# A gated-slot-attention and feed-forward layer: gates in the projections' banks, spread casts, k made token-major by TensorE

### Which function is being tuned?

```python
q = silu(x @ Wq);  k = silu(x @ Wk);  v = x @ Wv            # 4 heads of 256
f = log_sigmoid(x @ Wf) / 8;  s = 1 - exp(f)                # 4 heads of 64 slots
for t in range(T):                                          # per sequence and head
    hk = hk * exp(f_t) + k_t[:, None] * s_t[None, :]
    p  = softmax((q_t / 16) @ hk)
    hv = hv * exp(f_t)[:, None] + s_t[:, None] * v_t[None, :]
    o_t = p @ hv
o = o * rsqrt(mean(o * o) + 1e-5) * g_norm_w
x = layernorm(x + o @ Wo)
h = x @ W1 + b1
h = h + c * 0.1 * w_imag * sin(theta + 0.1 * h)             # c from theta, w_real, w_imag
y = layernorm(x + relu(h) @ W2 + b2)
```

### What was edited?

It has these parts. The gates' product of unit n+2 goes into bank 0 or 1, in the projections' numbering (table `NO`), right after the second half of v, ahead of the transposes of the output; the cumulative sum stays in bank 7. The token-major k is made by eight TensorE transposes into bank 5 and a ScalarE copy, and the DMA transposes of k go. In the first stage wk is loaded in halves, the gates of units 0 and 1 stand after q/k group 11, and their sums after groups 13 and 14; v of unit 0 moves into step 0, and wv is loaded ahead of x of unit 5. The casts of W1 and W2 to bf16 go from two in each of steps 1 to 16 to one in each of steps 3 to 12 and two in each of steps 13 to 23. Wo is staged in eight buffers instead of four, and GpSimd casts four of its eight blocks. SyncE loads a step's decay rows after the x load and the x transpose.

```diff
@@ sync
+            e.dma_start(out=IDB, in_=cidb_h.ap()).then_inc(s_id, 16)
             e.dma_start(out=TRI, in_=ctri_h.ap()).then_inc(s_const, 16)
...
-            k_transpose(0)
-            k_transpose(1)
...
             for i in range(8):
-                if i >= 4:
-                    e.wait_ge(s_wocast, i - 3)
                 hvc = 2 * HSLOT[i // 2] + i % 2
-                e.dma_start(out=XS(i % 4), in_=wo_h.ap()[hvc * 128:(hvc + 1) * 128, :]).then_inc(s_stg[i % 4], 16)
+                e.dma_start(out=WS(i), in_=wo_h.ap()[hvc * 128:(hvc + 1) * 128, :]).then_inc(s_stg[i], 16)
...
-                if n and n + 1 < NU and has_next(n + 1):
-                    k_transpose(n + 1)
                 if n and n + 1 < NU:
                     e.wait_ge(s_eb, n + 2)
                     e.dma_start(out=dec_h.ap()[n + 1:n + 2, :], in_=eb_u(n + 1, 127, 128)).then_inc(s_dec, 16)
-                    e.wait_ge(s_dec, 16 * (n + 1))
-                    load_decay(n + 1)
+                if n == 0:
+                    for m in range(4):
+                        e.wait_ge(s_wocp, m + 1)
+                        e.dma_start(out=XS(m), in_=x_ap[0, m * 128:(m + 1) * 128, :]).then_inc(s_xt[m], 16)
...
                 if n + 6 < NU:
                     e.wait_ge(s_xb[n % 2], 16 * (n // 2 + 2))
                     x_transpose(n + 6)
+                if n and n + 1 < NU:
+                    e.wait_ge(s_dec, 16 * (n + 1))
+                    load_decay(n + 1)
@@ gpsimd
+            load_half("wk", wk_h, 0, s_wk[0])
             e.dma_start(out=vb("wf", 0, 2048).rearrange("p (dc f) -> p dc f", dc=8),
                         in_=wf_h.ap().rearrange("(dc p) f -> p dc f", p=128)).then_inc(s_wf, 16)
-            load_w("wk", wk_h, s_wk)
+            load_half("wk", wk_h, 1, s_wk[1])
...
+                if n == 0:
+                    for i in range(4):
+                        e.wait_ge(s_stg[i], 16)
+                        e.tensor_scalar(WOv(i * 1024, 1024), WS(i), vf("gcols", i % 2, 1), -1.0, ALU.mult, ALU.mult).then_inc(
+                            s_wocp, 1)
...
+                for i in (range(n - 3, n - 2) if 3 <= n < 13 else range(2 * n - 16, 2 * n - 14) if 13 <= n < 24 else ()):
+                    if i < 16:
+                        to_bf16(w1b_h, w1_h, i, s_pre1)
+                    else:
+                        to_bf16(w2b_h, w2_h, i - 16, s_pre2)
@@ tensor
+                if u and has_next(n):
+                    ge(t, s_ot, n - 1)
+                    for qc in range(8):
+                        i_ = transpose(PB[5][:, qc * 128:(qc + 1) * 128], k_t(n, qc), IDB, qc == 0, qc == 7)
+                    i_.then_inc(s_kT, 1)
...
                 if n + 1 < NU:
                     v_half(n + 1, 1)
+                if n + 2 < NU:
+                    k = NO["z", n + 2]
+                    ge(t, s_pev, k - 1)
+                    gate(n + 2, PS[k % 2][:, 0:256])
                 m = n - 1
                 if 0 <= m < NU:
                     ge(t, s_oe, 2 * m + 2)
-                    ge(t, s_ot, m)
+                    ge(t, s_ktm, st(min(n + 1, NU)))
                     for i in range(8):
                         i_ = transpose(PB[5][:, i * 128:(i + 1) * 128], vb("obf", i * 128, 128), IDB, i == 0, i == 7)
                     i_.then_inc(s_oT, 1)
-                if n + 2 < NU:
-                    ge(t, s_hva, 2 * st(n + 1))
-                    gate(n + 2, PS[7][:, 0:256])
...
                 if n + 2 < NU:
                     ge(t, s_G, n + 3)
+                    ge(t, s_hva, 2 * st(n + 1))
                     cumsum(PS[7][:, 0:256], vf("g", 0, 256))
@@ vector: the casts of Wo, 4 in step 0 and 4 in step 1 before, are now blocks 4 to 7 at the end of step 0
@@ scalar
                 if len(G) > 0:
                     silu(*G[0])
+                if u and has_next(n):
+                    s.wait_ge(s_kT, st(n) + 1)
+                    ge(s, s_dk, st(n) - 1)
+                    s.activation(ktm(n, 0, 1024), PB[5][:, :], AF.Copy).then_inc(s_ktm, 1)
                 if len(G) > 1:
                     silu(*G[1])
```

More of the change, by code:

```diff
@@ L70, in build_program @@
     at.update({"w1": 0, "xf0": 32768, "xf1": 36864, "w2": 40960, "act": 73728, "sin": 98816,
-               "theta": 77056, "xb0": 82432})
+               "theta": 77056, "xb0": 61440, "wst": 82432})
     M = nc.alloc_sbuf_tensor("M", [128, 105016], BF16)
@@ L92, in build_program @@
     XS = lambda sl: vf("xt", sl * 1024, 1024)
+    WS = lambda i: vf("xt", i * 1024, 1024) if i < 4 else vf("wst", (i - 4) * 1024, 1024)
     xfm = lambda m, dc, n=128: vb("xfm", m % 6 * 1024 + dc * 128, n)
@@ L148, in build_program @@
     NG = 4 * (NU - 4)
-    def g_lo(n):
-        return NG * min(n, NU - 1) // (NU - 1)
     def groups(n):
-        return [(18 + 2 * min(n, NU - 1) + g, 4 + g // 4, g % 4) for g in range(g_lo(n), g_lo(n + 1))]
-    def v_no(m, hf):
-        return 16 + 2 * m + hf + g_lo(m)
+        lo, hi = (NG * min(i, NU - 1) // (NU - 1) for i in (n, n + 1))
+        return [(4 + g // 4, g % 4) for g in range(lo, hi)]
+    NO = {}
+    for i in range(16):
+        NO["t", i] = len(NO)
+        if i == 11:
+            NO["z", 0], NO["z", 1] = len(NO), len(NO) + 1
+    for n in range(NU):
+        for m, j in groups(n):
+            NO["qk", m, j] = len(NO)
+        for m in ((0, 1) if n == 0 else (n + 1,)):
+            if m < NU:
+                for hf in range(2):
+                    NO["v", m, hf] = len(NO)
+        if n + 2 < NU:
+            NO["z", n + 2] = len(NO)
+    ALLP = len(NO)
     def qk_done(m):
-        return 16 if m < 4 else [k for n in range(NU) for k, u, j in groups(n) if (u, j) == (m, 3)][0] + 1
-    def k_done(m):
-        return 16 if m < 4 else [k for n in range(NU) for k, u, j in groups(n) if (u, j) == (m, 1)][0] + 1
+        return (NO["t", 15] if m < 4 else NO["qk", m, 3]) + 1
     def v_done(m):
[L168 to L174, removed]
+        return NO["v", m, 1] + 1
     with contextlib.ExitStack() as stack:
@@ L184, in build_program @@
         s_wf = sem("wf_load")
-        s_wq, s_wk, s_wv = [sem("wq_load%d" % i) for i in range(2)], sem("wk_load"), sem("wv_load")
+        s_wq, s_wk = ([sem("%s_load%d" % (w, i)) for i in range(2)] for w in ("wq", "wk"))
+        s_wv, s_id = sem("wv_load"), sem("identity")
         s_pre1, s_pre2 = sem("w1_to_bf16"), sem("w2_to_bf16")
-        s_stg = [sem("wo_stage%d" % i) for i in range(4)]
+        s_stg = [sem("wo_stage%d" % i) for i in range(8)]
         s_xt, s_st = [sem("xt_load%d" % i) for i in range(4)], [sem("x1_store%d" % i) for i in range(4)]
@@ L193, in build_program @@
         s_yst = [sem("y_store%d" % i) for i in range(4)]
-        s_wocast = sem("wo_cast")
+        s_wocast, s_wocp = sem("wo_cast_dve"), sem("wo_cast_pool")
         s_dec = sem("decay_store")
@@ L201, in build_program @@
         s_proj, s_pev = sem("qkv_mm"), sem("qkv_ev")
[L202 to L206, removed]
+        s_G, s_bs, s_eb, s_enb, s_ef, s_np = (sem("softplus"), sem("cumsum"), sem("eb"), sem("enb"), sem("ef"),
+                                              sem("neg_p"))
+        s_S, s_sm, s_kT, s_ktm, s_pT, s_pt = (sem("score"), sem("score_ev"), sem("k_t"), sem("k_tm"), sem("p_t"),
+                                              sem("p_t_ev"))
         s_dk, s_hka, s_hkt, s_hkb = sem("dk_mm"), sem("hk_add"), sem("hk_decay"), sem("hk_bf")
@@ L235, in _ @@
         def _(e):
+            e.dma_start(out=IDB, in_=cidb_h.ap()).then_inc(s_id, 16)
             e.dma_start(out=TRI, in_=ctri_h.ap()).then_inc(s_const, 16)
-            e.dma_start(out=IDB, in_=cidb_h.ap()).then_inc(s_const, 16)
             e.dma_start(out=IDF, in_=cidf_h.ap()).then_inc(s_const, 16)
@@ L247, in x_transpose @@
                 if m >= 6:
-                    ge(e, s_z, m - 5)
-                    ge(e, s_proj, max(qk_done(m - 6), v_done(m - 6)))
+                    ge(e, s_proj, v_done(m - 6))
                 if m >= 8:
@@ L253, in x_transpose @@
                                       in_=vb("xb", m % 2 * 1024, 1024)).then_inc(s_xfm[m % 4], 16)
[L255 to L260, removed]
             def load_decay(m):
@@ L291, in _ @@
             for i in range(8):
-                if i >= 4:
-                    e.wait_ge(s_wocast, i - 3)
                 hvc = 2 * HSLOT[i // 2] + i % 2
-                e.dma_start(out=XS(i % 4), in_=wo_h.ap()[hvc * 128:(hvc + 1) * 128, :]).then_inc(s_stg[i % 4], 16)
-            for n in range(4):
-                e.wait_ge(s_wocast, 5 + n)
-                e.dma_start(out=XS(n), in_=x_ap[0, n * 128:(n + 1) * 128, :]).then_inc(s_xt[n], 16)
+                e.dma_start(out=WS(i), in_=wo_h.ap()[hvc * 128:(hvc + 1) * 128, :]).then_inc(s_stg[i], 16)
             for n in range(NU + 3):
                 if n == NU - 1:
-                    e.wait_ge(s_z, NU)
                     e.wait_ge(s_proj, ALLP)
@@ L355, in _ @@
         def _(e):
-            def load_w(name, h_, s):
```

(75 more changed lines are left out.)

### Where does the old version spend its time?

One profiled execution on the slowest core, in us unless ns is written; L12 is line 12 of the kernel. 1 busy time (PEld: TensorE's weight loads), 2 busy tenths in 40 slices (PEclk: granted clock), 3 DMA queues, 4 the chain that ended last, 5 costly groups with the idle time before them and its releaser, 6 DMA issues.

```text
span 1680.4 us, 31881 instructions; the slowest of 8 cores (1643.2 to 1680.4 us)
## 1 busy us (share of the span) xinstructions
PE 1540.5 (92%) x10931; PEld 839.1 (50%) x10931; DVE 768.8 (46%) x1585; ACT 663.5 (39%) x1328; POOL 154.5 (9%) x208
## 2 busy tenths in 40 slices
PE   5788789789899999977999999999999999999997
PEld 2455566466566666642444444444444444444443
DVE  0145445556455555564524416335254263352542
ACT  2334445456555655553314224134142142331421
POOL 2012122222111111131000000000000000000000
PEclk9889889999999999998999999999999999999999
DMA  9969787998955642249521120111111201101101
GB/s 145 141 169 146 127 152 146 101 152 153 207 111 108 110 106 85 83 124 307 200 72 51 26 76 26 51 51 47 55 51 26 75 26 52 54 21 61 40 4 48
DMA packets 148316, 158.86 MB, mean 95 GB/s; under 512 B 108191, under 2 KB 115773, under 8 KB 147646
## 3 DMA queue, kind: packets, MB, share of 16 engines
q1 hardware_dynamic: 132894, 107.80, 26.4%
q0 software_dynamic: 15264, 49.03, 16.7%
HBM read 123.47 MB, written 58.75 MB: 108 GB/s over the span
## 4 chain that ended last, share of the span: by engine, by line
PE 74%; DMA 7%; issue 6%; DVE 5%; ACT 4%; SPq 3%; DVEq 1%; POOL 0%; ACTq 0%; POOLq 0%
PE ps L646 26%; PE ps L636 25%; PE ps L456 9%; PE ps L479 6%; DMA M<-wk 2%; DMA M<-x1b 2%; PE ps L471 2%; ACT L968 2%; DMA dec<-M 1%; DVE M L766 1%; SPq L259 1%; DMA M<-dec 1%; DVE M L785 1%; PE ps L445 1%; PE ps L522 1%
## 5 line engine op out<-in xcount | busy, mean ns | idle before, releaser
L636 PE MATMUL ps<-M 128*128 128x512 bf16 x2048 | 446.1, 380 | 8.4 <-DMA M<-x1b 4.6
L646 PE MATMUL ps<-M 128*128 128x512 bf16 x2048 | 443.3, 379 | 0.0
L636 PEld LDWEIGHTS ps<-M 128*128 128x128 bf16 x2048 | 200.2, 98 | 253.1 <-issue 14.3
L646 PEld LDWEIGHTS ps<-M 128*128 128x128 bf16 x2048 | 200.4, 98 | 241.6
L863 DVE SCALAR_TENSOR_TENSOR M<-M,ps 128x512 bf16<-128x512 bf16 x256 | 190.4, 746 | 255.0 <-ACT M L1020 248.7
L1020 ACT ACTIVATE M<-ps,M 128x512 bf16<-128x512 f32 x256 | 174.6, 688 | 220.3 <-DVE M L863 167.0
L456 PE MATMUL ps<-M 128*128 128x128 bf16 x3584 | 223.2, 222 | 10.7 <-issue 10.7
L456 PEld LDWEIGHTS ps<-M 128*128 128x128 bf16 x3584 | 208.9, 99 | 21.5 <-issue 21.4
L829 DVE TENSOR_TENSOR M<-ps,M 128x512 f32<-128x512 f32 x64 | 41.2, 686 | 242.4 <-PE ps L646 241.7
L479 PE MATMUL ps<-M 128*128 128x512 bf16 x512 | 134.4, 410 | 6.4 <-DVE M L673 3.2
L465 PE MATMUL ps<-M 128*128 128x512 bf16 x512 | 123.3, 385 | 3.4 <-issue 3.4
(11 more groups left out here) (108 smaller groups left out, 1299.8 us busy)
## 6 DMA issues: line engine op xcount, KB each, us to landing
M<-x SPq DMA_DIRECT2D x32, 512.0 KB, 5.9
x1tm<-M SPq DMA_DIRECT2D x32, 512.0 KB, 4.3
M<-x1tm SPq DMA_DIRECT2D x32, 512.0 KB, 3.2
y<-M SPq DMA_DIRECT2D x32, 512.0 KB, 2.6
M<-x POOLq DMA_DIRECT2D x32, 256.0 KB, 5.4
w1b<-w POOLq DMA_DIRECT2D x16, 512.0 KB, 10.3
x1b<-M SPq DMA_DIRECT2D x32, 256.0 KB, 3.4
w2b<-w POOLq DMA_DIRECT2D x16, 512.0 KB, 12.4
```

Of the source, the lines that this page charges most:

```text
L636: i_ = t.matmul(HB[g % 4], W1v(dc * 4096 + fc * 128, 128), XF(c % 2, dc * CF, CF), start=dc == 0, stop=dc == 7)
L646: i_ = t.matmul(YB[n % 2][dh], ACTB(fc * CF + tt * 128, 128), W2C(fc * 1024 + dh * 512, 512), start=fc == 0, stop=fc == 31)
```

### How fast was the old version?

| | before |
|---|---|
| median time of 3 runs | 1696.79 us (1689.52 to 1698.08) |
| the profiled execution's own time | 1681.91 us |
| its span, slowest core | 1680.4 us (other cores from 1643.2 us) |
| TensorE (PE) busy | 1540.5 us, 92% |
| VectorE (DVE) busy | 768.8 us, 46% |
| ScalarE (ACT) busy | 663.5 us, 39% |
| GpSimd (POOL) busy | 154.5 us, 9% |
| PE busy from 200 to 300 us | 89.52 us, granted clock 0.91 |
| PE busy from 500 to 600 us | 92.08 us, granted clock 0.97 |
| mean DMA busy share from 200 to 400 us | 0.86 and 0.93 |

### What was predicted before the run?

In the recurrent stage TensorE was taken as busy nine tenths of the time, its remaining gaps being waits on a VectorE chain. The terms 8 + 9 - 13 + 12 + 4 gave 20 us less, 1677 us, range 1655 to 1699.

### Did it help?

Run time went down by 2.8%.

The changed kernel takes 1648.14 us (median of 4 executions, 1642.21 to 1743.48) against 1693.61 us before (4 executions, 1689.52 to 1698.08). The ratio of the others is 0.9719, 95% interval 0.967 to 0.9769. So the change is worth 2.8%, some 46 us. It was forecast at 20 us, with a range whose lower end was 1655 us.

What follows compares the result with a forecast made beforehand.

Steps and rivals of the forecast that it cites:

- The transfers: Whole kernel: thirty DMA transposes vanish and weight casts spread, so TensorE's unexplained issue gaps shrink; 12 us back, plus 4 for the clock.
- The clock: TensorE's clock was to fall less after gaps; 4 us gained.
- The decay loads: At the start, the decay round trip was to begin earlier, two transposes no longer queued ahead; no size of its own.
- The start: Before the steps: wk in halves and v of unit 0 off the path, against Wo casts; 8 us gained.
- The gates: In each step, the gates' product's wait for VectorE goes, part returning at a later copy; 0.3 us a step, about 9 us.
- The k part: Eight new TensorE transposes in each of 30 steps, 0.61 us a step, 18 us, perhaps 5 within waits; 13 us lost.
- The rival: ScalarE's copy of k delays squares and softmax chain every step, gaps persist; about 1706 us; slower overall was given 0.10.

### Why was the prediction right in direction and wrong in size?

The forecast was 20 us less, by five terms; 46 us were measured. **The main cause of the measured gain is that the DMA queues in the first 16 steps no longer carry two weight casts a step on top of everything else, above all on top of the transposes of k.** With the transposes of k on the DMA and the gates and decay loads in their old place, spreading the casts took the kernel from 1678.9 to 1653.4 us (averages, 25 us; ratio from 0.9983 to 0.9832), and with the decay loads late the ratio from 0.993 to 0.9786. In steps 4 to 15 the first pair gained 21 us on the median core: TensorE's gaps without a releaser fell from 17.8 to 4.8 us and the time lost to the lower clock from 14.5 to 6.0 us. The DMA share on one core between 100 and 400 us fell from 0.92 to 0.73.

**The transfers: forecast 16 us, of them 12 from gaps without a releaser and 4 from the clock. This is the step that failed, in size and in what it rested on.** It counted the vanished transposes first, and only the gaps of one core. Putting the transposes of k back on the DMA in the otherwise changed kernel cost nothing on balance: the ratio stayed at 0.9719. What costs most is dense casts and transposes that meet: with both, the slowest core lies 16 to 23 us above the mean core, with either gone 9 to 13 us. So the two parts stand in for each other in good part, and putting the dense casts back in the otherwise changed kernel showed less (1648.36 and 1655.25 us, 0.979 of the time before in the same series, against 0.9719). The forecast saw that the fastest core had half the gaps of the slowest, but did not turn it into a term: 12 us of the gain are the slowest core coming closer to the mean one. The clock was undersized too. Its mean over cores and executions rose from 0.971 to 0.987; (1 - clock) times the mean core's time is 49 us before and 21 us after, so the clock is worth up to 28 us, not 4. Part of this is the gates' place: with the casts spread and k on the DMA, the mean clock was 0.979 with the gates in the old place and 0.986 in the new. The lower clock followed gaps, as the 0.50 behind the 5.22 us gap at 193 to 198 us before. The Trainium skill, "TensorE: Matmul & The Clock Gate", in "HAM oscillation", describes a loop in which TensorE's work between waits is short and the slower clock returns each time; here it is seen behind single gaps, with 3.59 us for 32 matmuls behind that one and 1.95 us elsewhere.

**The decay loads: not a term of its own.** The forecast named only the earlier round trip at the start. Moving the loads behind the x load and the x transpose took 8.8 us from the slowest core and 13.3 us from the mean core while the casts were dense. With the casts spread the ratio went from 0.9832 to 0.9786, which is within the noise. SyncE's wait for the decay store to land, with the transposes of x behind it, went from 112 to 163 us on the eight cores to 30 to 42 us.

**The start: forecast 8 us.** At the mark of step 4 it was 14.6 us (163.4 to 148.8), but about 10 us when the four cores before with a clock of 0.81 are left out, so the forecast was near. 7.2 us come back when Wo is cast by VectorE again; the kernel's time then rises by 6.6 us, 0.77% by the ratios, whose intervals overlap. But with the new first stage and Wo's casts alone the kernel stayed at 0.9983 of the time before: step 4 began at 150.6 us, and steps 4 to 15 then took 268.5 us instead of 259.5. The early start was given back. That the same transfers were then pressed into the same steps is the likely reason, and was not shown. A gain at the start counted only once the queues had room.

**The gates: forecast 9 us, 0.3 us a step.** The mechanism was right: the wait for the hv update went, and a wait of 1 us a step for the later copy took its place. The size was too small: 0.5 to 0.6 us in each clean step (138.6 against 142.1 us for seven steps when the gates alone are moved; 138.5 against 142.8 in the kernel without the k part), and 0.7 to 1.15% of the whole, 11 to 19 us, in three pairs, of which the smallest is within the noise by its ratio. The product now fills the wait for the output's scaling too, which no longer shows in the steps.

**The k part: forecast 13 us lost, and its transfers as gain.** In clean steps it costs 0.51 us a step with the gates moved, near the 0.61 us that the forecast took for the eight transposes, but nothing with the gates in the old place (143.2 against 142.8 us for seven steps), where it runs in time that was a wait anyway. In steps 4 to 23, with casts on the queues, it costs 1.6 us instead of 10, so its relief of the queues gives back about 9 us there, an estimate from one execution of each. Over the whole kernel the ratios with and without it are equal, 0.9719, while the mean core is 6.9 us faster without it. The same seven steps take 142.1 us before and after the change: there gates and k cancel.

**The rival**, that ScalarE's copy of k delays the softmax chain in every step (1706 us), did not come true: the seven clean steps grow by 3.6 us with the k part, no more than TensorE's own time for the transposes; all waits of TensorE for ScalarE's evictions of v come to 9.1 us after, and the waits for the output's scaling vanished from the steps.

How much a part is worth depends on what else is there. Taken out of the changed kernel one upon the other, k, gates, casts and decay loads go with 0, 0.7, 1.4 and 0.5%, and 0.2% is left for the start and Wo; along one such chain the shares add up to the whole by themselves. On the mean core the decay loads alone gave 13.3 us, the casts alone 17.7 us and both together 22.3. The changed kernel with dense casts and the transposes of k on the DMA, gates moved, was not run; nor was the k part with dense casts and the gates in their old place.

### What carries over to other kernels?

Where several streams share the DMA queues, look at the share by stage and at what may meet in one step; spreading work that has slack, here casts that the tail alone needs, can be worth more than a shortening of the engine's chain (25 us here against 11 to 19 for the gates). Undoing one part at a time in the finished kernel hides parts that stand in for each other: put back pairs, or add a part to the kernel before. And on many cores, read the distance from the slowest to the mean core as a term by itself, as rare long waits hit one core or another and the slowest sets the time.

### What did the runs show of the hardware?

A transpose on the DMA is dear to the queues. Thirty of them, 256 KB each, left the hardware queue. Its packets took 428.8 us of all sixteen engines before and 380.7 us after, averaged over the eight cores: 1.6 us for each transpose. The changed kernel with k put back on the DMA took 445.4 us, which gives 2.2 us each. So a transpose moved at 120 to 165 GB/s, while the rest of that queue made 99.93 MB in 377.7 us on the slowest core after, 265 GB/s. The Trainium skill, "Advanced Engine Details and Errata", in "X-Bar Transpose (TRN2)", states that transpose DMAs are as fast as regular ones. In this mixed traffic they were not, and the measurement decides; these figures hold contention, and no run here timed a transpose alone.

TensorE can wait for its own instructions, as the times of its idle gaps say. Of 379 gaps of over 0.7 us without a releaser, between 160 and 700 us in the eleven kernels' traces, 321 end 1.2 to 1.6 us after a 16 KB packet of the instruction queue. Their sum over the eight cores is 105 to 147 us in the three kernels with the transposes of k on the DMA, dense casts and the decay loads early, 71 us in the one with the decay loads late, 56 to 81 us with the casts spread, and 38 to 58 us in the kernels without these transposes. So they mostly go with the load of the queues, but the DMA share does not set them by itself: it was 0.92 and 0.89 on one core with the decay loads early and late, and the sum 147 and 71 us. How the load delays the packet was not shown.

Four of the eight cores before the change showed a granted clock of 0.81, a value between the two levels (1.2 and 2.4 GHz), from 54 us at the latest to 212 us, wherever TensorE had no gap. From core 0:

```profile
120.00:130.00 10.00, 9.91 (x116) 7.10 (x115) 4.14 (x11) 6.33 (x14) 2.53 (x5) 0.81 0.99 174
...
214.00:218.00 4.00, 3.95 (x65) 3.27 (x63) 0.76 (x2) 2.65 (x9) 0.00 (x0) 1.00 1.08 104
```

In none of the other profiled executions did it last more than a few microseconds. Its cause is open. These four cores reached step 4 between 162 and 169 us, the other four between 154 and 164.
